# Deformable sampling by matmul: one matmul for each pixel row instead of one for two rows

## What was changed

Each pixel row gets 32 partitions of its own (28 in use) in the PSUM bank, in place of two rows of 28 side by side in 56. A sampling matmul covers one pixel row (28 weight columns) and the five image rows around it, in place of two pixel rows and six image rows. There are twice as many of them, and the tiles rel, wy and prod have five rows in place of six. The offsets tile om gets a pitch of 32 columns a row, so that its transposes land in the same places; its store grows from 224 to 256 columns. The branch for far offsets (`If general`), which these inputs don't take, follows suit.

```diff
-PXB = 2 * BLK
-PXP = 64 + PXB
+PITCH = 32
+PXP = 4 * PITCH
-SPAN = 6
+SPAN = 5
...
-    pair_row = np.arange(PXP) % 64 // BLK % 2
-    rows = pair_row.reshape(-1, 1) + 2 - np.arange(SPAN).reshape(1, -1)
+    pair_row = np.arange(PXP) // PITCH % 2
+    rows = np.tile(2 - np.arange(SPAN), (PXP, 1))
...
-        om_d = nc.dram_tensor("offsets", (PAIRS * BANDS, 128, GPX), F32, kind="Internal").ap()
+        om_d = nc.dram_tensor("offsets", (PAIRS * BANDS, 128, BAND * PITCH), F32, kind="Internal").ap()
...
-        om = sb("om", [128, GPX + 8])
+        om = sb("om", [128, BAND, PITCH])
...
                     sp.wait_ge(s["om_v"], g2 + 1)
-                    sp.dma_start(om_d[g2], om[:, 0:GPX]).then_inc(s["om_st"], 16)
+                    sp.dma_start(om_d[g2], om[:, :, :].rearrange("p r w -> p (r w)")).then_inc(s["om_st"], 16)
...
                         last = mm(Ob[64 * blk:64 * blk + 64, 64 * rp:64 * rp + 64].rearrange("p (i m) -> p i m", i=2)[:, :, 0:CH],
-                                  om[:, PXB * rp:PXB * rp + 64], offsets_of(blk), start=True, stop=True)
+                                  om[:, 2 * rp:2 * rp + 2, :].rearrange("p r w -> p (r w)"), offsets_of(blk), start=True, stop=True)
...
                 for k in range(*HALVES[half]):
-                    row = BAND * b + 2 * rp + tap(k)[0] - 2 + ZPAD
                     for i in range(2):
-                        for blk in range(2):
-                            at = 64 * i + 32 * blk
-                            dst = Vs[(n + i) % 4][64 * blk:64 * blk + PXB, 0:TAPS * SPAN * OWN]
-                            last = mm(dst.rearrange("p (o k r) -> p o k r", o=OWN, k=TAPS)[:, :, k, :],
-                                      xw[at:at + BC, g % 2, k, PXB * rp:PXB * rp + PXB],
-                                      z[at:at + BC, k, :, row:row + SPAN], start=True, stop=True)
+                        for y in range(2):
+                            row = BAND * b + 2 * rp + y + tap(k)[0] - 2 + ZPAD
+                            pixels = slice(BLK * (2 * rp + y), BLK * (2 * rp + y) + BLK)
+                            for blk in range(2):
+                                at, to = 64 * i + 32 * blk, 64 * blk + PITCH * y
+                                dst = Vs[(n + i) % 4][to:to + BLK, 0:TAPS * SPAN * OWN]
+                                last = mm(dst.rearrange("p (o k r) -> p o k r", o=OWN, k=TAPS)[:, :, k, :],
+                                          xw[at:at + BC, g % 2, k, pixels], z[at:at + BC, k, :, row:row + SPAN],
+                                          start=True, stop=True)
                         if k == TAPS - 1:
                             last.then_inc(s["v_pe"], 1)
...
-                stt(out=om[:, 0:GPX], in0=Ob[:, 0:GPX], scalar=1.0 / WSCALE2, in1=ramp[:, :], op0=ALU.mult, op1=ALU.add)\
-                    .then_inc(s["om_v"], 1)
+                stt(out=om[:, :, 0:BLK], in0=Ob[:, 0:GPX].rearrange("p (r w) -> p r w", w=BLK), scalar=1.0 / WSCALE2,
+                    in1=ramp[:, :].rearrange("p (r w) -> p r w", w=BLK), op0=ALU.mult, op1=ALU.add).then_inc(s["om_v"], 1)
```

More of the change, by code:

```diff
@@ L286, in result_from @@
         def result_from(blk):
-            turned_y = Zp[0:PX2, 0:YCH * PXP].rearrange("p (c n) -> p c n", c=YCH)
-            return turned_y[:, :, 64 * blk:64 * blk + PXB].rearrange("p c (r w) -> p c r w", w=BLK)
+            turned_y = Zp[0:PX2, 0:YCH * PXP].rearrange("p (c b r w) -> p c b r w", c=YCH, b=2, r=2)
+            return turned_y[:, :, blk, :, 0:BLK]
         def result_to(y, blk):
@@ L405, in _ @@
                                 at = 64 * i + 32 * blk
-                                sp.dma_start(g_om[64 * i:64 * i + PX_ROW + 1, GPX * blk:GPX * blk + GPX],
-                                             om_d[BANDS * q + b, at:at + PX_ROW + 1, :]).then_inc(s["g_om"], 16)
+                                sp.dma_start(g_om[64 * i:64 * i + PX_ROW + 1, GPX * blk:GPX * blk + GPX]
+                                             .rearrange("p (r w) -> p r w", w=BLK),
+                                             om_d[BANDS * q + b, at:at + PX_ROW + 1, :]
+                                             .rearrange("p (r w) -> p r w", w=PITCH)[:, :, 0:BLK])\
+                                    .then_inc(s["g_om"], 16)
                     sp.wait_ge(s["g_stat"], 1)
@@ L660, in _ @@
                             for blk in range(2):
[L661 to L664, removed]
+                                for y in range(2):
+                                    to, px = 64 * blk + PITCH * y, GPX * blk + BLK * (2 * rp + y)
+                                    mm(Ob[to:to + BLK, 64 * rp:64 * rp + 64].rearrange("p (i m) -> p i m", i=2)[:, :, 0:CH],
+                                       g_om[:, px:px + BLK], offsets_of(0), start=True, stop=True)
                         for k in range(TAPS):
@@ L672, in _ @@
                                     for blk in range(2):
[L673 to L677, removed]
+                                        for y in range(2):
+                                            to, px = 64 * blk + PITCH * y, GPX * blk + BLK * (2 * rp + y)
+                                            last = mm(Vs[0][to:to + BLK, 0:H * OWN].rearrange("p (r o) -> p o r", o=OWN),
+                                                      g_xw[64 * i:64 * i + W, k, px:px + BLK],
+                                                      z[64 * i:64 * i + W, k, :, ZPAD:ZPAD + H], start=True, stop=True)
                                     last.then_inc(s["g_v"], 1)
@@ L891, in _ @@
             v.memset(hidz[:, :, :, :], 0.0).then_inc(s["zeroed"], 1)
-            v.memset(om[:, GPX:GPX + 8], 0.0)
+            v.memset(om[:, :, :], 0.0)
             for bank in Vs[:-1]:
@@ L1011, in offsets @@
                     dve.wait_ge(s["oh_lo"], 2 * g)
-                v.tensor_scalar(omx[:, :], om[:, 0:GPX], -W - 4.0, W + 4.0, ALU.max, ALU.min).then_inc(s["omx_v"], 1)
+                v.tensor_scalar(omx[:, :].rearrange("p (r w) -> p r w", w=BLK), om[:, :, 0:BLK], -W - 4.0, W + 4.0, ALU.max, ALU.min).then_inc(s["omx_v"], 1)
             def row_offsets(g):
```

## The program it belongs to

```python
def _forward(x, w_off, b_off, w, b, gamma, beta):
    om = conv(x, w_off) + b_off                       # 27 channels, 3x3
    dy, dx, m = om[:, :9], om[:, 9:18], sigmoid(om[:, 18:])
    py = dy + row + ky;  px = dx + column + kx        # for each tap and pixel
    sampled = vmap(_bilinear)(x, py, px) * m[:, None]
    y = einsum('nckhw,ock->nohw', sampled, w.reshape(Cout, C, 9)) + b
    ...                                               # batch norm over all images
    return relu(y * gamma + beta)
x = x + _L0_conv_ref(_gn(x), ...)
x = x + _L1_conv_ref(_gn(x), ...)
```

## Where the time went without the edit

| | before |
|---|---|
| time, median of 3 runs | 1775.76 us (1772.07 to 1781.14) |
| the profiled execution, slowest core | 1778.8 us |
| TensorE busy, matmuls | 1587.4 us (89%), 50342 instructions |
| TensorE busy, weight loads | 1127.5 us (63%), 50342 instructions |
| VectorE busy | 1501.1 us (84%) |
| ScalarE busy | 1306.1 us (73%) |
| GpSimd busy | 699.3 us (39%) |

### One profiled run, no edit

One profiled execution on the slowest core, in us unless ns is written; L12 is line 12 of the kernel. 1 busy time (PEld: TensorE's weight loads), 2 busy tenths in 40 slices (PEclk: granted clock), 3 DMA queues, 4 the chain that ended last, 5 costly groups with the idle time before them and its releaser, 6 DMA issues. The chain is left out here.

```text
span 1778.8 us, 111771 instructions; the slowest of 8 cores (1738.8 to 1778.8 us)
## 1 busy us (share of the span) xinstructions
PE 1587.4 (89%) x50342; PEld 1127.5 (63%) x50342; DVE 1501.1 (84%) x2743; ACT 1306.1 (73%) x2280; POOL 699.3 (39%) x601
## 2 busy tenths in 40 slices
PE   4879999899899999989898999999999999988873
PEld 2447676666666666666666666666666667666653
DVE  5549898889898898988888988899989888888875
ACT  4377687788777887777777777788788778667653
POOL 6263344335433443433443344344434444323310
PEclk9777889999999999999999999999999999999985
DMA  5142232322323232322323223232322322221122
GB/s 161 36 112 83 60 96 65 100 55 81 93 66 94 67 102 61 92 76 69 89 65 99 54 76 95 60 100 63 107 56 78 96 65 73 69 50 57 48 75 91
DMA packets 113401, 139.41 MB, mean 78 GB/s; under 512 B 27345, under 2 KB 101521, under 8 KB 110869
## 3 DMA queue, kind: packets, MB, share of 16 engines
q1 hardware_dynamic: 112917, 132.19, 26.8%
HBM read 30.27 MB, written 44.96 MB: 42 GB/s over the span
## 5 line engine op out<-in xcount | busy, mean ns | idle before, releaser
L586 PE MATMUL Vs<-z,xw 32*56 32x48 f32 x32256 | 648.4, 218 | 68.6 <-issue 55.8
L586 PEld LDWEIGHTS Vs<-z,xw 32*56 32x56 f32 x32256 | 528.5, 131 | 269.7 <-issue 222.2
L1044 DVE TENSOR_TENSOR prod<-Vs,wy 120x432 f32<-120x432 f32 x896 | 508.1, 598 | 83.2 <-PE Vs L586 81.7
L1053 DVE TENSOR_REDUCE yp<-prod 120x16 f32<-120x864 f32 x448 | 471.0, 1051 | 11.6
L794 ACT ACTIVATE dist<-Db 128x448 f32<-128x448 f32 (+1 forms) x560 | 279.5, 499 | 189.4 <-PE Db L563 186.1
L494 PE MATMUL Cv<-asp,dw 128*64 128x448 f16 x2520 | 356.8, 375 | 16.0 <-DVE xa L974 4.2
L802 ACT ACTIVATE xw<-dist 128x448 f32<-128x448 f32 (+1 forms) x560 | 302.3, 540 | 17.8
L1259 POOL TENSOR_TENSOR bsp<-xn,bsp 64x896 f16<-64x896 f32 x128 | 233.0, 1820 | 203.6 <-ACT bsp L740 203.4
L1277 POOL TENSOR_TENSOR wy<-wy,mask 120x432 f32<-120x432 f32 x112 | 106.3, 949 | 408.1 <-issue 257.3
L1248 POOL TENSOR_TENSOR asp<-xn,asp 64x784 f16<-64x784 f32 x128 | 207.5, 1621 | 133.9 <-ACT asp L734 127.8
L525 PE MATMUL Ob<-bsp,woff 128*32 128x224 f16 x5376 | 231.1, 270 | 29.4 <-issue 27.8
(11 more groups left out here) (134 smaller groups left out, 1611.9 us busy)
## 6 DMA issues: line engine op xcount, KB each, us to landing
bwin<-bsp SPq DMA_DIRECT2D x448, 66.0 KB, 2.3
awin<-asp SPq DMA_DIRECT2D x448, 58.0 KB, 2.1
xa<-in_x SPq DMA_DIRECT2D x16, 1568.0 KB, 8.0
x<-xn SPq DMA_DIRECT2D x64, 392.0 KB, 3.5
offsets<-om SPq DMA_DIRECT2D x112, 112.0 KB
x_own<-xa SPq DMA_DIRECT2D x128, 24.5 KB
xa<-x_own SPq DMA_DIRECT2D x4, 784.0 KB, 9.6
out<-last_mem SPq DMA_DIRECT2D x8, 392.0 KB, 4.0
```

Of the source, the lines that this page charges most:

```text
L586: last = mm(dst.rearrange("p (o k r) -> p o k r", o=OWN, k=TAPS)[:, :, k, :], xw[at:at + BC, g % 2, k, PXB * rp:PXB * rp + PXB], z[at:at + ...
L1044: v.tensor_tensor(prod[:, n % 2, i, :, :], Vs[u % 4][0:PXP, 0:m * OWN].rearrange("p (o m) -> p o m", o=OWN), wy[:, g % 2, 2 * rp + i, :, : ...
L1053: v.tensor_reduce(yp[:, q % 2, RPS * b + rp, :, :], prod[:, n % 2, :, :, :], AX.X, ALU.add)\
```

## Forecast, written ahead of the run

TensorE and VectorE were taken to share the limit, TensorE being fuller. 67 us on TensorE and a few us of its waits for VectorE gave about 70 us off 1776: 1705 us, range 1640 to 1860.

## On the chip

Run time went up by 51.3%.

| | before | after |
|---|---|---|
| time, median | 1778.45 us (1772.07 to 1790.25, 4 runs) | 2683.71 us (2680.82 to 2694.55, 4 runs) |
| ratio to before | | 1.513, 95% interval 1.5085 to 1.5175 |
| profiled execution, slowest core | 1778.8 us | 2692.8 us |
| mean granted TensorE clock, slowest core | 0.937 | 0.768 |

A forecast was written before the change was run, and what follows sets the result against it.

The forecast's parts named there:

- VectorE's saving: Narrower products and sums on VectorE: 67 and 68 us, 135 us in all, plus some 10 us in the tents.
- Neither the issue rate nor shared rows seem to forbid eight at once: TensorE's sampling: eight tiles could run side by side, judged from starts within 20 to 40 ns in the offset convolution.
- a tap's time by its columns: TensorE's sampling: with eight tiles at once, a tap falls from 0.100 to 0.083 us, 67 us less over 4,032 taps.
- The way to the other side: TensorE's sampling pairs don't overlap beyond 12.5 ns each: 403 us more, about 2150 us; slower by over 0.5% had 0.27.

## Review

### Why the prediction was wrong

The forecast was 1705 us, faster, with a range to 1860; the kernel took 2684 us.

**The main cause.** TensorE's instructions arrive in packets of 16 KB, 256 instructions each, here called a block, and in a kernel that is short of them a block takes 3.87 us (median), 4.1 us of the span on average (2693 us for 650). The change raised the packets from 398 to 650, since it doubled the sampling matmuls and their weight loads. Three measurements show that this count, and not the new shape, set the time: the old shape with every sampling matmul sent twice, 650 packets too, took 2683.8 us; the new shape with a fifth of its moving columns took 2744 us, though at a lower granted clock; the new shape with half of its matmuls, 398 packets, took 1754.7 us, so 252 packets more cost 929 us, 3.7 us each. In the changed kernel's trace 288 of 290 gaps of over 1 us between TensorE's starts fall on a boundary of 256 instructions, and cut bursts of 80 sampling matmuls into 59 and 21 or 6 and 74.

The Trainium skill's page "Runtime: NRT & Kernel Launch", section "Instruction fetch mechanics", says that instruction memory is refilled in blocks of 16 KiB, 256 instructions; the packets and the boundaries here agree. It also says that crossing such a block is mostly hidden, because dispatch is slower than the refill. Before the change that held for most blocks (53 gaps over 1 us at boundaries, 90 us, in 398 blocks); in the changed kernel it didn't (288 gaps in 650 blocks, 548 us of them right behind a packet), and the measurement decides.

**VectorE's saving: right in size, without worth.** The prediction took 75 ns off a product and 151 ns off a sum. Measured: 598 to 526 ns and 1051 to 901 ns. With the narrower tiles in place and half of the new matmuls, so no more packets than before, the kernel was only 1.2% faster; with a quarter of them, 272 packets, it was 8.7% faster. So a good part of what VectorE and TensorE could have given was held back by instruction delivery before the change as well, where half of the blocks took 4.02 us or less. How the 8.7% divides between fewer packets and less sampling isn't separated fully, but TensorE's busy time fell by 10 us only between the last two.

**"Neither the issue rate nor shared rows seem to forbid eight at once": the step that failed.** From this step the prediction took 67 us off TensorE for twice the instructions. It read the rate from the first 40 ns of a burst and took it for a rate that TensorE can hold, and its sum had no term for the arrival of the instructions. Two limits lay behind it. The small one: a pair in a burst at full clock took 13.4 ns before and 9.1 ns after (medians of the starts), where a tap's time by its columns would have needed 0.083 us for 16 pairs, 5.2 ns each. A tap went from 8 x 13.4 = 107 ns to 16 x 9.1 = 145 ns, 152 us more over 4,032 taps, in place of 67 us less. With 8 moving columns a pair still took 8.5 ns, with eight tiles side by side and, in the kernel with half of the matmuls, with four: what is left there is a cost of each pair. The large one is delivery, 3.7 us for each of 252 more blocks; a rate read inside a burst leaves the waits between blocks out.

**The way to the other side: right direction, wrong mechanism.** As the strongest way to a slower kernel the prediction named pairs that don't overlap beyond 12.5 ns each and gave 2150 us. They did overlap better than that, and the kernel was 534 us slower still. The old shape sent twice gives the check: its pairs took 13.8 ns in a burst, so 32,256 more are 445 us, and the kernel rose by 906 us.

**Where the 905 us lie.** In the profiled runs, 484 us are matmul busy time and 430 us idle time. Of the busy time 249 us are sampling (648 to 897). The rest is the other matmuls, which ran slower: an offset matmul took 344 ns in place of 270, with a mean granted clock of 0.77 in place of 0.94. The doubled old shape took as long at 0.92, with 2206 us busy and 476 us idle in place of 2071 and 621. TensorE worked longer and waited less, with the same median of 3.87 us from block to block. That holds within bounds only, as at a clock of 0.62 the kernel with 8 columns took 60 us more; what the clock alone costs isn't separated.

### What to carry to other kernels

Count the instructions of an engine before splitting its work into more and smaller ones, and set the packets of its instruction queue against the span. Here a block of 256 took about 3.9 us wherever delivery was the limit, 15 ns an instruction (all runs used eight cores; one core alone wasn't tried); before the change 398 packets in 1778 us were one each 4.5 us, which was already the warning, and so were waits before matmuls with "issue" as their releaser. A rate read inside a short burst is no rate for the whole kernel.

### What the runs showed of the hardware that was not expected

- The distance between blocks hardly depends on the work: medians of 3.87 us in all three kernels with 650 packets, at mean clocks of 0.77, 0.92 and 0.62. After TensorE crosses a boundary the next packet of the queue starts about 1.2 us later, takes about 1.1 us, and where TensorE had to wait, it starts about 1.4 us after the packet's end: 3.7 us, nearly the whole distance. In all seven traces 95 of 100 packets start 3.4 us or more after the one before, in the kernel before the change (median 3.98 us) as in the one with a quarter of the matmuls (5.52 us): what the kernels have in common is this least distance. Why the next packet isn't asked for earlier stays open.
- The sixteen DMA engines were not full: in the changed kernel the packets of all queues took under 20% of their time.
- A moving operand of 8 columns in place of 40 left a pair at 8.5 ns in place of 9.1 with all of the matmuls, and the kernel with half of the matmuls got 4.3% slower with it (1754.7 to 1829.5 us), with the mean granted clock at 0.82 in place of 0.95. Less sampling work in the array went with a lower clock, and that cost more than the columns had.
